# A test of weights moved from the head of a state-space kernel into its stage of states, and a head by chunk

**Profiler page.** The page is one execution under the profiler, slowest core; times in us unless marked ns, Lnnn a source line. Parts: engine busy times, 40 slices in busy tenths (PEclk is TensorE's granted clock), DMA queues, the critical chain, the costliest instruction groups (busy, mean ns, idle before and its releaser), DMA issues. The chain is left out here.

```text
span 1226.4 us, 14741 instructions; the slowest of 8 cores (1217.8 to 1226.4 us)
## 1 busy us (share of the span) xinstructions
PE 986.5 (80%) x5596; PEld 790.9 (64%) x5596; DVE 965.2 (79%) x908; ACT 658.3 (54%) x1053; POOL 568.6 (46%) x160
## 2 busy tenths in 40 slices
PE   8637977898698978897789869896769757678996
PEld 5226656775587557865677658766656457667885
DVE  4659869896989789886989698987988899973413
ACT  4444674558546654567555844565456844520531
POOL 2026545564566525654566456653653067741000
PEclk8858988989799978898899878897889878978999
DMA  9874044302440146101420234003200550435000
GB/s 275 264 145 131 1 48 160 111 1 10 131 138 1 21 69 202 45 1 41 150 87 1 24 134 178 1 3 70 69 1 1 103 192 1 122 115 167 1 1 19
DMA packets 58985, 99.12 MB, mean 81 GB/s; under 512 B 38240, under 2 KB 44640, under 8 KB 51104
## 3 DMA queue, kind: packets, MB, share of 16 engines
q1 hardware_dynamic: 55248, 86.60, 26.5%
q0 software_dynamic: 3664, 11.53, 3.0%
HBM read 94.98 MB, written 3.28 MB: 80 GB/s over the span
## 5 line engine op out<-in xcount | busy, mean ns | idle before, releaser
L1129 POOL TENSOR_TENSOR hx<-dtu,b_all 128x2048 f32<-128x2048 f32 x64 | 291.3, 4553 | 451.3 <-DVE hx L1042 189.3
L564 PE MATMUL bank<-diag_b,dtuT 128*128 128x128 f32 x2048 | 319.7, 325 | 109.3 <-DVE hx L1021 103.1
L564 PEld LDWEIGHTS bank<-diag_b,dtuT 128*128 128x128 f32 x2048 | 306.4, 237 | 141.9 <-issue 126.1
L1140 POOL TENSOR_TENSOR hx<-hx,c_all 128x2048 f32<-128x2048 f32 x56 | 253.3, 4523 | 60.5 <-DVE hx L1025 57.9
L542 PE MATMUL bank<-ident,hx 128*128 128x128 f32 x1792 | 227.5, 283 | 49.4 <-DVE hx L1042 38.8
L828 ACT ACTIVATE bank<-dt,aneg 128x512 f32<-128x512 f32 x256 | 171.6, 688 | 153.8 <-DVE hx L1025 151.7
L542 PEld LDWEIGHTS bank<-ident,hx 128*128 128x128 f32 x1792 | 210.0, 147 | 57.2 <-DVE hx L1042 42.3
L1021 DVE TENSOR_TENSOR_SCAN hx<-bank,hx 128x512 f32<-128x512 f32 x128 | 147.6, 1204 | 34.0 <-ACT bank L828 20.5
L1021 DVE TENSOR_TENSOR_SCAN hx<-bank,hlast,hx 128x512 f32<-128x512 f32 x128 | 154.8, 1261 | 18.5 <-ACT bank L828 18.4
L828 ACT ACTIVATE hx<-dt,aneg 128x512 f32<-128x512 f32 x256 | 167.6, 710 | 0.1
L1025 DVE TENSOR_TENSOR_SCAN hx<-hx,hlast,bank 128x512 f32<-128x512 f32 x128 | 154.9, 1261 | 13.3 <-ACT hx L828 13.1
(11 more groups left out here) (122 smaller groups left out, 1037.4 us busy)
## 6 DMA issues: line engine op xcount, KB each, us to landing
c_all<-bc_rows SPq DMA_DIRECT2D x28, 1024.0 KB, 8.0
b_all<-bc_rows SPq DMA_DIRECT2D x16, 1024.0 KB, 12.0
diag_b<-diag_rows SPq DMA_DIRECT2D x16, 1024.0 KB, 6.9
h_True<-h_dram POOLq DMA_DIRECT2D x2, 4096.0 KB, 20.5
win<-w_in_dram SPq DMA_DIRECT2D x4, 1024.0 KB, 5.6
hx<-h_dram SPq DMA_DIRECT2D x4, 1024.0 KB, 13.9
w_True<-w_dram POOLq DMA_DIRECT2D x3, 1024.0 KB, 14.0
wout<-w_out_dram SPq DMA_DIRECT2D x4, 512.0 KB, 8.6
```

The source lines that it names most:

```text
L564: i = pe.matmul(slot[n][:, t * P:(t + 1) * P], dtuT[:, t, c * P:(c + 1) * P], diag_b[:, (PE_GROUPS.index(g) * GROUP + n) * NT + t, :], sta ...
L1129: pool.tensor_tensor(buffer(u, k)[:], dtu[u % 2][:, c:c + 1, :].to_broadcast([P, GROUP, TOK]), b_all[POOL_GROUPS.index(g)][:], ALU.mult).t ...
L1140: pool.tensor_tensor(buffer(u, k)[:], buffer(u, k)[:], c_all[g][:], ALU.mult).then_inc(hc_pool, 1)
```

**Starting point.**

- median of 3 runs: 1233.16 us (1224.84 to 1251.56)
- the profiled execution: 1228.33 us, span 1226.4 us
- PE, PEld: busy 986.5 us (80%), 790.9 us (64%)
- DVE, ACT, POOL: busy 965.2 us (79%), 658.3 us (54%), 568.6 us (46%)
- granted TensorE clock, slowest core: 0.877 of full speed
- c_all<-bc_rows, b_all<-bc_rows: 1024 KB each, median 8.0 and 12.0 us from issue to landing

**Reference program.**

```python
def mamba_mixer(x, ipw, cw, cb, xpw, dtw, dtb, A_log, Dp, opw):
    xz = jnp.einsum('bld,ed->ble', x, ipw)
    xi, z = jnp.split(xz, 2, axis=-1)
    ...   # xc: causal convolution of xi with 4 taps
    xc = jax.nn.silu(xc + cb[None, :, None])
    u = jnp.moveaxis(xc, 1, 2)
    xdb = jnp.einsum('ble,re->blr', u, xpw)
    dt_in, Bm, C = jnp.split(xdb, [DT_RANK, DT_RANK + D_STATE], axis=-1)
    dt = jax.nn.softplus(jnp.einsum('blr,er->ble', dt_in, dtw) + dtb)
    A = -jnp.exp(A_log)
    def step(h, inp):
        dt_t, B_t, C_t, u_t = inp
        dA = jnp.exp(dt_t[..., None] * A)
        h = dA * h + (dt_t * u_t)[..., None] * B_t[:, None, :]
        return (h, jnp.einsum('ben,bn->be', h, C_t))
    ...
    y = jnp.moveaxis(ys, 0, 1) + u * Dp
    y = y * jax.nn.silu(z)
    return jnp.einsum('ble,de->bld', y, opw)
...
h = jax.nn.silu(_tlin(x, w1_w, w1_s)) * _tlin(x, w2_w, w2_s)
h = jax.nn.gelu(_tlin(h, h1_w, h1_s), approximate=False)
h = jax.nn.gelu(_tlin(h, h2_w, h2_s), approximate=False)
return _tlin(h, w3_w, w3_s)
```

**Change tried.**

- The eleven low-bit tests leave the head. In stage 6 the pieces are loaded into the buffers of C, which are free there, and ScalarE takes the absolute value of the low 16 bits as integers with a sum; the flag is made at that stage's end.
- In the head, SiLU, softplus and the products of dt and u go by chunk. Only chunk 0 is finished ahead of stage 0; the rest of the softplus, the gates' projections and the second set of diagonals are done inside stage 0. VectorE convolves three chunks there and TensorE one.
- VectorE makes the first injection in GpSimd's place, and the first stage's diagonals from B transposed by TensorE, with no trip through DRAM.
- The square sums of the first normalisation are worked out from the moments.
- Places in the three tables move, in the stages with outputs and in the stage of states.

```diff
+PE_CONV_FIRST = (2,)
+DVE_CONV_FIRST = (0, 1, 3)
...
 TENSOR_AT = {
-    "full": {"sum": 0.5, "z3": 1, "tail": 1, "out": 1.5, "dtT1": 2.5, "norm": 4.5, "x0": 5, "x2": 5.5, "dtT2": 6.5,
-             "conv0": 6.5, "conv1": 7, "xdb": 8.5, "dt": 9, "dtT3": 9.5, "back0": 11, "back1": 11.5, "z01": 12,
-             "dtT0": 13, "back2": 14.5, "z2": 15},
-    "state": {"sum": 0.5, "z3": 1, "tail": 1, "out": 2, "dtT1": 2.5, "norm": 6, "x0": 7, "x2": 7.5, "dtT2": 5,
-              "conv0": 8.5, "conv1": 9, "xdb": 10.5, "dt": 11.5, "dtT3": 9.5, "z01": 13, "dtT0": 15.5, "z2": 14}}
+    "full": {"sum": 0.5, "first0": 1, "z3": 1, "tail": 1, "out": 1.5, "dtT1": 2.5, "first1": 3, "norm": 4.5,
+             "x0": 5, "x2": 6, "dtT2": 6.5, "conv0": 6.5, "conv1": 6.5, "xdb": 8.5, "dt": 9, "dtT3": 9.5,
+             "back0": 10.5, "back1": 11.5, "z01": 12, "dtT0": 13, "back2": 14, "z2": 14.5},
+    "state": {"sum": 0.5, "z3": 1, "tail": 1, "out": 2, "dtT1": 2, "dtT2": 4.5, "norm": 5, "x0": 6.5, "x2": 7,
+              "conv0": 8.5, "conv1": 9, "dtT3": 9.5, "xdb": 11.5, "dt": 12.5, "z01": 14, "low": 15, "z2": 15,
+              "dtT0": 15.5}}
 SCALAR_AT = {
-    "full": {"tail": 0.5, "z3": 1.5, "squares": 2.5, "dtT1": 3, "normalise": 4, "hnT": 4.5, "x0": 5.5, "x2": 6, "y0": 6.5,
-             "dtT2": 7, "conv0": 7, "conv1": 7.5, "silu": 8, "xdb": 8.5, "dt": 9.5, "exp": 10, "y1": 9.5, "dtT3": 10.5,
-             "ln": 11, "z01": 12.5, "skip": 13, "dtT0": 13.5, "y2": 14, "z2": 15.5},
-    "state": {"tail": 0.5, "z3": 1.5, "dtT1": 3, "squares": 3.5, "normalise": 6, "hnT": 6.5, "dtT2": 5.5, "x0": 7.5,
-              "x2": 8, "conv0": 9, "conv1": 9.5, "silu": 10, "xdb": 11, "dt": 12, "exp": 12.5, "dtT3": 10,
-              "ln": 14, "z01": 13.5, "z2": 14.5, "skip": 15.5, "dtT0": 15.5}}
+    "full": {"tail": 0.5, "first_ln": 1, "z3": 1.5, "first0": 2.5, "squares": 2.5, "dtT1": 3, "first1": 4,
+             "first_skip": 4, "normalise": 4, "hnT": 4.5, "x0": 5.5, "x2": 6, "y0": 6.5, "dtT2": 7, "conv0": 7,
+             "conv1": 7.5, "silu": 8, "xdb": 8.5, "dt": 9.5, "exp": 10, "dtT3": 10.5, "y1": 11, "ln": 11, "z01":
+             12.5, "skip": 13, "dtT0": 13.5, "y2": 13.5, "z2": 15},
+    "state": {"z3": 1.5, "low0": 2, "tail": 2, "low1": 3, "dtT1": 3, "squares": 3, "low2": 3.5, "low3": 4.5,
+              "normalise": 5, "dtT2": 5, "hnT": 5.5, "low4": 6.5, "x0": 7, "low5": 8, "x2": 8, "low6": 8.5,
+              "low7": 9, "conv0": 9, "conv1": 9.5, "low8": 11, "silu": 11, "dtT3": 11, "low9": 12, "xdb": 12,
+              "low10": 13, "dt": 13, "exp": 14.5, "z01": 14.5, "ln": 15, "z2": 15.5, "skip": 15.5, "dtT0": 15.5}}
 VECTOR_AT = {
-    "full": {"gate3": 1.25, "residual0": 2, "residual1": 2.25, "convolve": 6.5, "rest": 10.5, "sum": 12.5,
-             "gate0": 11.25, "gate1": 12.25, "gate2": 15.25},
-    "state": {"gate3": 1.5, "residual0": 2.5, "residual1": 3, "convolve": 8.5, "rest": 13.5, "sum": 15}}
-
-ROOT_BEHIND = {"full": 3, "state": 5}
-
-LOW_BITS_AT = 1
+    "full": {"first_rest": 0.75, "gate3": 1.25, "first_sum": 2, "residual0": 2.5, "residual1": 2.5, "convolve":
+             6.5, "rest": 10.5, "gate0": 12.25, "gate1": 12.25, "sum": 12.5, "gate2": 14.75},
+    "state": {"gate3": 1.5, "residual0": 2.5, "residual1": 3, "convolve": 8.5, "rest": 14.75, "sum": 15,
+              "exact": 15.25}}
+
+ROOT_BEHIND = {"full": 3, "state": 3}
...
+        first_rows_full, inverse_made = sem("first_rows_full"), sem("inverse_made")
...
         def raw_piece(i):
 
-            return flat((dt[1], dtu[1], hx[3], hx[4])[i % RING])[:, 0:piece].bitcast(I32)
-
-        low_any = flat(uu[1]).bitcast(I32)
+            return flat(c_all[i % RING])[:, 0:piece]
+
+        def low_halves(i):
+            return raw_piece(i).bitcast(I16).rearrange("p (n b) -> p n b", b=2)[:, :, 0]
...
+        def first_rows(t, rows):
+
+            return ysum[1][:, t * ROWS + rows.start:t * ROWS + rows.stop]
...
+            def load_raw_pieces():
+                for i in range(len(pieces)):
+                    if i < RING:
+                        await_product(sp, last_output(STATE_ONLY - 1), STEPS - NG + i)
+                    else:
+                        sp.wait_ge(low_made, i - RING + 1)
+                    sp.dma_start(raw_piece(i).rearrange("p (c o) -> p c o", o=pieces[i].shape[2]),
+                                 pieces[i]).then_inc(raw_loaded[i % RING], 16)
...
             def load_diagonals(v, i):
-                sp.wait_ge(diag_stored, 32 * (v + 1))
+                sp.wait_ge(diag_stored, 32 * v)
...
                     await_product(sp, last_output(v - 1), STEPS - NG + g)
+                if v == STATE_ONLY + 1:
+                    sp.wait_ge(low_made, len(pieces))
...
+            store_zeros()
...
-            for i in range(len(pieces)):
...
-                if i >= RING:
-                    sp.wait_ge(low_made, i - RING + 2)
-                sp.dma_start(raw_piece(i).rearrange("p (c o) -> p c o", o=pieces[i].shape[2]),
-                             pieces[i].bitcast(I32)).then_inc(raw_loaded[i % RING], 16)
...
-                store_diagonals(u)
+                if u > 0:
+                    store_diagonals(u)
...
+                if u == STATE_ONLY:
+                    load_raw_pieces()
...
+            def transpose_b():
+
+                pe.wait_ge(xdb_made, 1)
+                for t in range(NT):
+                    i = pe.transpose(first_rows(t, slice(0, ROWS)), xdb[:, t * P:(t + 1) * P], ident[0:ROWS, 0:ROWS])
+                i.then_inc(first_rows_full, 1)
...
+                pe.wait_ge(low_made, len(pieces))
+                for n in range(len(pieces)):
+                    i = pe.matmul(ysum[1][0:1, 0:1], low_sum[:, n:n + 1], ones[:], start=(n == 0), stop=(n == len(pieces) - 1))
+                i.then_inc(low_all_made, 1)
...
                 if u == 0 and c == 1:
+                    for i in range(2):
+                        pe.wait_ge(diag_b_loaded[i], 16)
+                if u == STATE_ONLY + 1 and c == 1:
                     pe.wait_ge(exact_made, 1)
...
+                for n in range(2):
+                    if u == 0 and at == place[f"first{n}"]:
+                        in_projection_z(0, (2 * n, 2 * n + 1))
...
-                if u == 0 and at == LOW_BITS_AT + 1:
+                if u == STATE_ONLY and at == place["low"]:
                     sum_low_bits()
...
-            keep_warm(86)
+            keep_warm(78)
             norm_transposes(0)
             in_projection_x(0, range(EC))
-            for n in range(len(PE_CONV)):
+            for n in range(len(PE_CONV_FIRST)):
                 convolve(0, n)
-            keep_warm(30)
             x_projection(0)
+            keep_warm(6)
+            transpose_b()
             dt_projection(0)
-            in_projection_z(0, range(EC))
+            keep_warm(20)
             dtu_transposes(0, 0)
...
+            def note_low_halves(i):
+
+                act.wait_ge(raw_loaded[i % RING], 16 * (i // RING + 1))
+                act.activation(low_halves(i), low_halves(i), ACT.Abs, accum_out=low_sum[:, i:i + 1]).then_inc(low_made, 1)
...
+                if v == 0:
+                    act.wait_ge(y_made, NT)
+                else:
+                    act.wait_ge(sq_made, NT * (v + 1))
...
+            def silu_first(c):
+
+                if c in DVE_CONV_FIRST:
+                    act.wait_ge(conv_done, (TAPS - 1) * (DVE_CONV_FIRST.index(c) + 1))
+                else:
+                    act.wait_ge(conv_taken, EC)
+                act.activation(uu[0][:, c, :], uu[0][:, c, :], ACT.Silu).then_inc(u_made, 1)
...
+            def softplus_exp(v, cs=slice(0, EC)):
+                h, n = v % 2, cs.stop - cs.start
+                act.wait_ge(dt_taken, 2 * (EC * v + cs.stop))
+                act.activation(dtu[h][:, cs, :], dtu[h][:, cs, :], ACT.Exp, scale=-1.0).then_inc(e_made, n)
+                act.wait_ge(e_made, EC * v + cs.stop)
                 act.wait_ge(tail_saved, v // HALVES + 1)
-                act.activation(soft, dtu[h][:], ACT.Identity, bias=1.0).then_inc(one_e_made, 1)
...
+            def softplus_ln(v, cs=slice(0, EC)):
+                h, n = v % 2, cs.stop - cs.start
+                act.wait_ge(rest_made, 2 * EC * v + (EC if n == EC else 2 * cs.start + n))
+                act.activation(dtu[h][:, cs, :], dtu[h][:, cs, :], ACT.Ln, bias=1.0).then_inc(ln_made, n)
...
-                if u == 0 and at == LOW_BITS_AT:
-                    act.wait_ge(low_made, len(pieces) + 1)
-                    act.activation(flat(uu[1]), low_any, ACT.Copy, accum_out=low_sum[:]).then_inc(low_added, 1)
+                for i in range(len(pieces)):
+                    if u == STATE_ONLY and at == place[f"low{i}"]:
+                        note_low_halves(i)
...
+                for n in range(2):
+                    if u == 0 and at == place[f"first{n}"]:
+                        take_z(0, (2 * n, 2 * n + 1))
+                if u == 0 and at == place["first_ln"]:
```

(190 more changed lines are left out.)

64 lines of the change are left out of this document (15 added, 49 removed).

**Effect.** The edit saved 2.8% of the run time.

The changed kernel takes 1193.12 us in the median, the kernel before 1229.0 us beside it: a ratio of 0.9718, 95% interval 0.9647 to 0.979. (The slowest of the four runs of each kernel, 1259.01 and 1251.56 us, was disturbed and is left out of the ratio; in the former the cores of one die were granted 0.78 of the clock and the others 0.87 to 0.89.) The profiled execution took 1191.55 us, with a span of 1189.7 us on core 6, the slowest; the eight cores lie between 1173.1 and 1189.7.

What follows compares the result with a forecast made beforehand. The prediction took the weights streamed for the low-bit test to bound the work ahead of the first stage. 1228 less 34 (head), plus 12 (stage 0), plus 8 (tests) made about 1214 us; it predicted 1213, between 1196 and 1229.

Steps and rivals of the forecast that it cites:

- the head: Ahead of stage 0: with no weights loaded there, the first scan comes at about 52 us, 34 us earlier.
- the give-back in stage 0: Three quarters of the 9.5 us of softplus and products, second diagonals and gates' projections move into stage 0, costing 12 us.
- the stage of states: Eleven tests on ScalarE, about 2.1 us each, 23 in all; tests in front of decays delay scans, priced at 8 us.
- The copy of the projection: In the head: copied at 42.4 us before, put near 35 with one chunk less on TensorE and SiLU by chunk.
- B was put 12 us behind it: In the head: B lands some 12 us after the projection's copy, ahead of VectorE's injection and diagonal products.
- bound by the weights: Ahead of stage 0: weights streamed for the low-bit test are the bound; VectorE begins softplus only after the eleventh test, 63.6 us.
- The rival's stall at the start of the last stage: Last stage's start: the later softplus stalls it by 8 us more, part of the roughly 1245 us case.
- The forecast's slow case: ScalarE's 23 us land on scans, last stage stalls 8, stage 0 gives back 20: about 1245 us; slower by over 2%: 0.07.

**Why the prediction was wrong.**

The change was forecast as a gain of 15 us, within 2%, at 1213 us with a range from 1196 to 1229; it gave 36 us (1229.0 to 1193.12). The direction was right, the size was not. The main cause of the gain is the head: the first scan runs 41 us earlier (86.5 to 45.6 us). What the forecast missed is elsewhere: five stages that it never priced got 14 us shorter, and without that the time would have been inside the range.

- **Left out: the moved places in the stages with outputs.** The sum had three terms, the head, the give-back in stage 0 and the stage of states. But the diff also moves the gates, the residuals, the back transposes and the sums' copies in the stages with outputs. Stages 1 to 5 fell from 657.5 to 643.1 us in the median of the cores. With those places alone put back the five stages took 663.0 us and the kernel 1209.33. This is the step that failed: a term put at nothing without a reason. VectorE's waits for TensorE's back transposes fell from 7.7 to 2.1 us in two stages and those for the output projection from 5.0 to 0.7: the gates come later and the transposes earlier. The places were put back together, so which of them bring how much stays open.
- **The head: 34 us forecast, 41 measured.** The copy of the projection was put at 35 us and came at 31.1; B was put 12 us behind it and landed 9.3 behind it. The step was right in kind and 7 us too small.
- **What bounds the head: only partly as forecast.** It was said to be bound by the weights, with VectorE's softplus waiting for the last test. With the weights neither loaded nor tested in the old head, and nothing else changed, the first scan came at 69.3 us and the kernel took 1216.5: 17 of the 41 us. They came through the queue and not through the softplus: the store of the rows of B and C stood behind the last loads, which wait for tests to free their buffers, and landed at 61.4 us instead of 45.7. B, behind it, was the last to come in either case (81.98 us, with VectorE's products done at 73.1, in the kernel before). The other 24 to 25 us come from the earlier projection (12.4) and from B without the scattered diagonals ahead of it in the queue (12.9; B landed 22.2 us behind the projection's copy with them, 9.3 without), as the traces have it; no run takes these two apart. Had the weights been all, the work by chunk would have been worth nothing.
- **The give-back in stage 0: 12 us forecast.** At the full clock it was 5 to 8 us (135.4 to 137.5 against about 130). On four cores the clock granted to TensorE was never above 0.81 of the full 2.4 GHz from 20 to 179 us, neither of its two levels of 1.2 and 2.4; from 75 to 135 us TensorE was busy for 58.8 of the 60 us on the slowest core, and the stage took 146 to 148. On the slowest core 19 us were given back. The forecast had no term for the clock.
- **The stage of states: 8 us forecast for ScalarE's tests, 8.2 measured.** With the tests left out, the same core's stage fell from 122.2 to 114.0 us and the scans' idle time, mostly for decays, from 15.3 to 6.8. The eleven tests cost 27.5 us of ScalarE there (2501 ns each, beside 0.2 us each for the sum's read), more than the 23 of the forecast; most of it fits into idle time. That the whole stage also rose by 8.4 us on the slowest cores (114.0 to 122.4) is luck: VectorE's long products, told below, made up some 6 us of it (122.2 to 116.3 with them gone). With these products but without the tests the stage took 113.8 to 113.9 us on four cores, no longer than the 114.4 of the kernel before, so other changes in that stage gave about as much back.
- **The rival's stall at the start of the last stage.** The forecast's slow case had the later softplus stall that start by 8 us. A stall of that size came, on five of eight cores, but by another way: GpSimd's first injection starts as soon as the first of the four products of dt and u is made, and VectorE's other three then take 10.4 us instead of 1.8. With the injection held back behind all four products they took 2.5 us on every core. The injection starts as early in the kernel before, but there the products took 2.49 us and the injection 6.09 instead of 4.51; why the other engine is held after the change is not shown.

The Trainium skill's page "SBUF — State Buffer" says in its section "Terms" that VectorE and GpSimd share a pair of ports under an exclusive lock, held for a whole instruction, and that the loser blocks. The trace agrees: the two products that take longest need 4.98 us instead of 0.68, about one injection of 4.5 us more, and where the products go first the injection takes 1.58 us more.

Put together on the slowest cores of the two profiles: 40.9 us from the head and 24.0 from stages 1 to 5 (14 on most cores; the slow core before had 664.7), less 19.0 in stage 0, 8.4 in stage 6 and 0.8 elsewhere, are the 36.7 us between the spans of 1226.4 and 1189.7. A core with neither the low clock nor the collision gained 48 us (1221.7 to 1173.5).

**What to carry to other kernels.**

Price every hunk of a diff, a moved number in a table of places too: a quarter step to one and a half steps of a gate, a transpose or a sum, times five stages, made 14 us here, more than the moved tests cost. When a load is called the bound of a head, follow the queue to what waits behind it: the weights held up the store of B's rows, and with them gone B still came last, behind the scattered diagonals. And when one engine starts on another's first result, look at both for an instruction that has become longer: either can be the one that is held. Here it was GpSimd for 1.6 us before and VectorE for 8.6 us after, and a later start took 6 us off that core's stage (122.2 to 116.3).

**What the runs showed of the hardware.**

- The highest granted clock stood at 0.81 for about 160 us on pairs of neighbouring cores: from 20 to 179 us on 2, 3, 6 and 7 in the changed kernel's profile and on 0 and 1 in two others, while the other cores of the same die reached 1.00. With the weights left out of the old head, cores 2 and 3 had it from 1090 us on. Which pair has it changes from run to run; the runs do not show why stage 0 meets it in three of the four profiles of the changed kernel and its variants, and not in the one with the old places or in that of the kernel before. The Trainium skill's page "TensorE: Matmul & The Clock Gate" tells, in "Seeing it yourself", of a current limiter at 13/16 of the clock that takes a whole die. The level agrees with 0.81; that a whole die takes it does not agree with the pairs seen here.
- ScalarE needed 2.50 us for the absolute value of 2048 numbers of 16 bits, every second one of a row, in place and with a sum, where a copy of 2048 whole words with a sum took 1.90.
